# Writing out every engine loop of a transformer program on one Trainium2 core

## The chip, the core and the metric

The program runs on one core of one Trainium2 chip. A core has TensorE (PE; its weight loads are listed as PEld), VectorE (DVE), ScalarE (ACT), GpSimd (POOL) and SyncE (SP). Each runs its own instruction stream through a sequencer of its own and meets the others at semaphores. DMAs are issued here by SP, and for gathered rows by POOL. The metric is the time of one execution on the device, in microseconds.

## What is computed

Four layers over x of shape (4, 1024, 128), each as `x = x + layernorm(layer(layernorm(x)))`:

```python
# 1: causal attention, 16 heads of 8, rotary q and k
scores = jnp.where(causal, -jnp.inf, jnp.einsum('bhqd,bhkd->bhqk', q, k) * scale)
out = jnp.einsum('bhqk,bhkd->bhqd', jax.nn.softmax(scores, axis=-1), v)
# 2: 8 experts, each row goes to the one of highest affinity
h = jax.nn.relu(_layernorm(xs, ln_g[e], ln_b[e]) @ w1[e].T + b1[e]);  ye = xs + h @ w2[e].T + b2[e]
# 3: attention with one head of 128, scores scaled by bands of their sigmoid before the softmax
attn = jax.nn.softmax(sps_pro(jnp.einsum('bsd,btd->bst', q, k) * SCALE), axis=-1)
# 4: row-wise layers and 8 experts with fixed rows (no loops in the kernel)
```

## The kernel before

The kernel is eight stages one after the other, each with a code block per engine: `project_heads`, `causal_attention`, `merge_heads`, `route`, `experts`, `combine_and_project`, `banded_attention` and `rows_and_static_experts`. `route` and the last stage have no loop. The other six loop over batches or tiles with `Fori`, a loop that the engine's sequencer runs itself: it counts in a register, computes from it the addresses and the values that waits compare with, and branches back at the end.

There are four kinds of loop.

- `pairs` (L94) runs a body for two batches at a time. B is 4, so its `Fori` has one trip and then the body once more with a constant; no jump back is taken. SP and DVE of the projection, and DVE, ACT and PE of the merge, use it.
- A plain `Fori(0, B // 2)` has two trips and one jump back: POOL, ACT and PE of the projection (L208, L254, L298), POOL of the merge (L852), PE of the way back (L1298).
- `batches` (L429 in the causal attention, L1383 in the banded one) has three trips and then the body with b = 3 as a constant, on all five engines, or four in the banded stage: two jumps back.
- `rounds` (L1065, experts) has nine trips of four tiles and the tenth round as a constant: eight jumps back.

So in `batches` and `rounds` the last pass of each stage is already the same body with constants instead of registers.

In the causal attention a batch is four groups of four heads, a group is twelve steps. Per step PE makes four score blocks (L491), three banks of scores for the row maxima (L511, L507) and the products with V (L538); ACT takes the exponentials (L620), DVE the maxima (L586), POOL masks the diagonal (L681). Once per group PE turns the maxima (L521). SP loads the next batch's operands while the present one is computed.

In `experts` a tile is 128 rows of one expert. PE turns the rows (L1099), makes the hidden layer (L1107) and the output (L1117); ACT applies relu (L1147); DVE copies the expert's first weights (L1158), scales the rows (L1160) and adds the bias (L1178). The expert number comes from memory: `expert` (L1070) loads it into a register, once per tile on PE and ACT and twice on DVE. That stays.

In the banded attention a row of 128 queries ends with L1548 on DVE.

Of the kernel before, what the change touches and what calls it, by code (L numbers as in the profile page):

```python
# [8 lines left out]
B, S = 4, 1024  # L9
# [83 lines left out]

def pairs(eng, body):  # L94

    with eng.Fori(0, B // 2 - 1) as p:
        body(p, False)
    body(B // 2 - 1, True)

# [15 lines left out]
def project_heads(nc, io, keep):  # L115
# [4 lines left out]
    with ExitStack() as ctx:  # L120
# [15 lines left out]
        s_x, s_w = [m.sem(f"x_loaded{b}") for b in range(B)], m.sem("w_loaded")  # L136
# [18 lines left out]
        @block.sync  # L155
        def _(sp):
            rows = io["x"].rearrange("b (t p) d -> b p t d", p=P)
            for b in range(B):
                sp.dma_start(X[:, b * TB:(b + 1) * TB, :], rows[b]).then_inc(s_x[b], 16)
                if b == 1:  # L160
                    sp.dma_start(W[:, :, :], io["l0_w"][:, 0:5, :]).then_inc(s_w, 16)
                    sp.dma_start(rope[:, :, :], io["rope"]).then_inc(s_w, 16)
            sp.wait_ge(s_c, 7)
            for w, dst in enumerate((Q4, K4)):
                sp.dma_start(dst[9 * HD:P, :, :, :].rearrange("p g h s -> p (g h) s"),
                             pads[9 * HD:P, w, :].unsqueeze(1).broadcast_to([P - 9 * HD, H, S])).then_inc(s_pad, 16)
            for h in range(2):
                sp.sem_inc(s_out[h], 32)

            def body(p, last):  # L170
                if last:

                    sp.wait_ge(s_out[0], 64)
                    load_operands(sp, io, keep, 0, 0)
                for h in range(2):
                    b = 2 * p + h
                    for w, dst in enumerate(("q_parts", "k_parts")):
                        sp.wait_ge(s_p3, 2 * b + w + 1)
                        sp.dma_start(io[dst][:, bass.ds(b, 1), :, :].rearrange("i b r s -> r (b i) s"),
                                     split[:, h, w, :, :]).then_inc(s_out[h], 16)  # L180

            pairs(sp, body)
            sp.wait_ge(s_pad, 32)
            for h in range(2):
                sp.wait_ge(s_out[h], 32 * (B // 2) + 32)

        @block.gpsimd
        def _(pool):
# [18 lines left out]
            done(pool.memset(Vone[:, :, :, :, HD:HD + 1], 1.0), 10)  # L207
            with pool.Fori(0, B // 2) as p:  # L208
                for h in range(2):
# [11 lines left out]
        def _(dve):  # L221
# [23 lines left out]

            with dve.Fori(0, B // 2 - 1) as p:
                pair(p, s_x[0:2])
            pair(B // 2 - 1, s_x[2:4])

        @block.scalar  # L250
        def _(act):
            act.sem_inc(s_vk, 1)
            act.sem_inc(s_r1, 2)
            with act.Fori(0, B // 2) as p:  # L254
                def keep_xnT(h):
# [38 lines left out]
        def _(pe):  # L294
            pe.sem_inc(s_tr, 2)
            pe.wait_ge(s_c, 2)
            pe.wait_ge(s_w, 32)
            with pe.Fori(0, B // 2) as p:  # L298
                def turned(h):
# [87 lines left out]
def causal_attention(nc, io, keep):  # L387
# [10 lines left out]
    with ExitStack() as ctx:  # L398
# [29 lines left out]

        def batches(eng, body):  # L429

            with eng.Fori(0, B - 1) as b:
                body(b, False)
            body(B - 1, True)

        @block.sync
        def _(sp):
# [32 lines left out]

            batches(sp, body)  # L470
            sp.wait_ge(s_is, 1)
# [6 lines left out]
        def _(pe):  # L478
# [86 lines left out]

            batches(pe, body)

        @block.vector
        def _(dve):
# [34 lines left out]

            batches(dve, body)
            dve.wait_ge(s_sums, 16)
# [3 lines left out]
        def _(act):  # L610
# [36 lines left out]

            batches(act, body)

        @block.gpsimd  # L650
        def _(pool):
# [52 lines left out]

            batches(pool, body)

# [6 lines left out]
def merge_heads(nc, io, keep):  # L713
# [3 lines left out]
    with ExitStack() as ctx:  # L717
# [23 lines left out]
        s_yn, s_x, s_xn, s_xh = m.sem("y_normed"), m.sem("x_updated"), m.sem("xn_ready"), m.sem("xn_kept_steps")  # L741
# [36 lines left out]
        def _(dve):  # L778
# [44 lines left out]

            pairs(dve, body)

        @block.scalar
        def _(act):
# [19 lines left out]

            pairs(act, body)

        @block.gpsimd  # L850
        def _(pool):
            with pool.Fori(0, B // 2) as p:  # L852
                for h in range(2):
# [4 lines left out]
                for h in range(2):  # L858
                    b = 2 * p + h
# [10 lines left out]
        def _(pe):  # L870
# [24 lines left out]

            pairs(pe, body)

# [136 lines left out]
def experts(nc, io, keep):  # L1034
# [4 lines left out]
    with ExitStack() as ctx:  # L1039
# [23 lines left out]
        ROUNDS = MAXTILES // RING  # L1063

        def rounds(eng, body):  # L1065
            with eng.Fori(0, ROUNDS - 1) as k:
                body(k, False)
            body(ROUNDS - 1, True)

# [4 lines left out]
        def _(sp):  # L1074
# [12 lines left out]

            rounds(sp, body)
            for r in range(RING):
# [3 lines left out]
        def _(pe):  # L1093
# [38 lines left out]

            rounds(pe, body)

        @block.scalar
        def _(act):
# [12 lines left out]

            rounds(act, body)  # L1150

        @block.vector
        def _(dve):
# [26 lines left out]

            rounds(dve, body)


def combine_and_project(nc, io, keep):
# [5 lines left out]
    with ExitStack() as ctx:  # L1190
# [11 lines left out]
        s_g = [m.sem(f"rows_back{b}") for b in range(B)]  # L1202
# [24 lines left out]
        def _(dve):  # L1227
# [30 lines left out]
            assert B == 4  # L1258
            pairs(dve, lambda p, last: pair(p, s_g[2:4] if last else s_g[0:2]))

        @block.scalar
        def _(act):
# [28 lines left out]

            pairs(act, body)

        @block.tensor
        def _(pe):
            pe.sem_inc(s_tr, 2)
            pe.wait_ge(s_w, 32)
            with pe.Fori(0, B // 2) as p:  # L1298
                for h in range(2):
                    b = 2 * p + h  # L1300
# [43 lines left out]
def banded_attention(nc, io, keep):  # L1344
# [4 lines left out]
    with ExitStack() as ctx:  # L1349
# [32 lines left out]

        def batches(eng, body):  # L1383
            with eng.Fori(0, B - 1) as b:
                body(b, False)
            body(B - 1, True)

# [5 lines left out]
        def _(sp):  # L1393
# [18 lines left out]
            sp.dma_start(keep["next_b_rows"][:], io["next_b"].rearrange("(a d) -> a d", a=1).broadcast_to([P, D])).then_inc(s_fw, 16)  # L1412
            batches(sp, body)
            sp.wait_ge(s_fw, 80)

        @block.tensor
        def _(pe):
# [40 lines left out]

            batches(pe, body)

        @block.scalar
        def _(act):
# [39 lines left out]

            batches(act, body)

        @block.vector
        def _(dve):
# [74 lines left out]

            batches(dve, body)

# [538 lines left out]
```

## Time and profile before

| what | value |
|---|---|
| time, median of 3 runs | 1252.93 us (1251.18 to 1258.09) |
| the profiled execution's own time | 1252.17 us |
| its span, first to last instruction | 1250.5 us |
| busy PE / DVE / ACT / POOL | 74% / 66% / 55% / 22% |
| mean granted clock of TensorE | 0.861 |

The page of the profile gives shares over the whole span. The stages follow each other with little overlap (causal attention about 90 to 597 us, experts 743 to 838, banded attention 939 to 1119), so what a stage is limited by is read in its own stretch: the windows view gives busy times and granted clock of a stretch, the timeline view single instructions, and the view of one source line the instructions of the sequencers (marked q behind the engine's name), which count as busy nowhere. The time that a stage takes per group or tile is read as the distance of an instruction that comes once in each.

### The profile page before, as it was taken

The numbers are of one execution on the slowest core, as the hardware profiler recorded it, in microseconds if no ns is written. First come the engines' busy times: TensorE is split into PE (matmuls) and PEld (weight loads), VectorE is DVE, ScalarE is ACT, GpSimd is POOL, SyncE is SP. The second block draws the span as 40 slices with busy tenths as digits, with TensorE's granted clock in tenths as the row PEclk, the third lists the DMA queues.
The fourth block names the chain that finished last, engine by engine and source line by source line (L and its number), as shares of the span: only waits on it lengthen the run. The fifth ranks groups of instructions, "written<-read, shape, count | busy, mean of one in ns | idle before, by whom it ended". The sixth has DMA issues, their size and how long they took to land. (4 is left out here: it accounts for less than half of the span.)

```text
span 1250.5 us, 22538 instructions
## 1 busy us (share of the span) xinstructions
PE 923.1 (74%) x5995; PEld 532.6 (43%) x6043; DVE 822.0 (66%) x2095; ACT 687.3 (55%) x1410; POOL 275.3 (22%) x355
## 2 busy tenths in 40 slices
PE   5548999899989999998133019970665999967875
PEld 3223344334434444432133018960332767656754
DVE  6649688768877888770486204435736899977734
ACT  2330777767767777777011005540336899955764
POOL 3450222212222222222044440007100000002221
PEclk9777899989999999999665559995777999987987
DMA  9433022202221111000720311221004000000001
GB/s 216 151 113 103 9 62 73 72 30 73 75 64 50 63 57 57 23 19 27 208 102 16 99 47 55 59 57 50 14 0 160 13 13 15 8 3 1 2 17 51
DMA packets 50807, 72.77 MB, mean 58 GB/s; under 512 B 7836, under 2 KB 36124, under 8 KB 47772
## 3 DMA queue, kind: packets, MB, share of 16 engines
q1 hardware_dynamic: 48668, 67.44, 17.7%
q0 software_dynamic: 2048, 4.20, 1.2%
q8 instruction: 47, 0.77, 0.3%
q14 instruction: 44, 0.36, 0.1%
HBM read 41.08 MB, written 24.38 MB: 52 GB/s over the span
## 5 line engine op out<-in xcount | busy, mean ns | idle before, releaser
L586 DVE TENSOR_REDUCE p_block_max<-p_sq 128x4 f32<-128x512 f32 x576 | 362.3, 685 | 95.9 <-PE p_sq L511 95.8
L620 ACT ACTIVATE p_probs<-p_st 128x512 f32<-128x512 f32 (+3 forms) x768 | 333.5, 499 | 117.0 <-PE p_st L491 105.6
L491 PE MATMUL p_st<-q_operands,k_operands 128*128 128x512 bf16 (+3 forms) x721 | 232.4, 329 | 16.3 <-issue 7.8
L511 PE MATMUL p_sq<-k_operands,q_operands 96*128 96x128 bf16 (+3 forms) x1152 | 220.7, 285 | 7.7 <-DVE p_block_max L586 5.5
L538 PE MATMUL p_o_ps<-p_probs,v_with_ones 128*32 128x512 f32 (+3 forms) x1536 | 165.6, 504 | 0.6 <-ACT p_probs L620 0.6
L491 PEld LDWEIGHTS p_st<-q_operands,k_operands 128*128 128x128 bf16 x768 | 73.6, 97 | 174.7 <-ACT p_probs L620 140.7
L511 PEld LDWEIGHTS p_sq<-k_operands,q_operands 96*128 96x128 bf16 x1152 | 102.7, 101 | 72.6 <-DVE p_block_max L586 16.5
L681 POOL TENSOR_SCALAR_AFFINE_SELECT p_probs<-p_probs 128x512 f32<-128x512 f32 x128 | 81.4, 636 | 172.7 <-ACT p_probs L620 169.1
L1147 ACT ACTIVATE p_hT<-p_h_ps,ln_b 128x128 f32<-128x128 f32 x160 | 45.7, 369 | 109.4 <-PE p_h_ps L1107 108.9
L1440 PEld LDWEIGHTS p_y_ps<-VP,p_pT 128*128 128x128 f32 x512 | 61.6, 197 | 33.7 <-ACT p_pT L1484 28.0
L1440 PE MATMUL p_y_ps<-VP,p_pT 128*128 (+1 forms) x512 | 67.6, 287 | 10.4 <-ACT p_pT L1484 5.1
L1469 ACT ACTIVATE p_band_signs<-p_s_ps 128x1024 bf16<-128x1024 f32 x64 | 73.2, 1380 | 0.0
L1423 PE MATMUL p_s_ps<-kT,p_q 128*128 (+1 forms) x128 | 63.5, 621 | 8.4 <-DMA p_q<-qT 4.5
L507 PE MATMUL p_sq<-tri,ident_bf 128*128 128x512 bf16 x128 | 51.7, 404 | 21.0 <-DVEq L593 17.3
L1158 DVE COPY p_w_tile<-w_all 128x512 f32 x40 | 17.1, 428 | 74.3 <-issue 51.2
L1912 POOL TENSOR_TENSOR X<-X,p_yn 128x512 f32<-128x512 f32 (+1 forms) x6 | 9.8, 1633 | 252.4 <-DVE p_yn L1684 252.4
L1511 DVE TENSOR_SCALAR p_band_terms<-p_x 128x1024 bf16<-128x1024 f32 x64 | 41.2, 685 | 32.4 <-ACT p_x L1467 32.4
L1223 POOL DMA_INDIRECT p_back<-sorted_out,pos x32 | 32.3, 1011 | 110.9 <-POOLq L1039 101.5
L538 PEld LDWEIGHTS p_o_ps<-p_probs,v_with_ones 128*32 128x32 f32 x1536 | 30.5, 108 | 59.0 <-issue 28.7
L1099 PE MATMUL p_x_ps<-ident,p_xs 128*128 128x128 f32 x40 | 11.5, 294 | 57.5 <-DMA p_xs<-sorted_in 57.5
L1484 ACT ACTIVATE p_pT<-p_t_ps 128x1024 f32<-128x1024 f32 x32 | 43.9, 1371 | 13.3 <-PE p_t_ps L1432 13.3
L666 POOL CAST p_max_parts<-p_negmax 32x128 bf16<-32x128 f32 x16 | 4.5, 284 | 203.0 <-ACT p_negmax L625 203.0
(220 smaller groups left out, 1512.6 us busy)
## 6 DMA issues: line engine op xcount, KB each, us to landing
q_operands<-q_parts SPq DMA_DIRECT2D x48, 192.0 KB
k_operands<-k_parts SPq DMA_DIRECT2D x48, 192.0 KB
heads_out<-p_o_sb SPq DMA_DIRECT2D x32, 256.0 KB, 2.3
w_all<-in_w SPq DMA_DIRECT2D x2, 2048.0 KB, 15.8
f_w<-in_f_w SPq DMA_DIRECT2D x2, 2048.0 KB, 10.0
q_parts<-p_split SPq DMA_DIRECT2D x4, 768.0 KB, 3.5
k_parts<-p_split SPq DMA_DIRECT2D x4, 768.0 KB, 3.5
sorted_in<-p_zeros SPq DMA_DIRECT2D x1, 2560.0 KB, 10.5
```

What stands on the lines that cost most here:

```text
L491: pe.matmul(st[(GH * s + h) % ST_RING][:, 0:w], K4[:, g, h, kb * P:(kb + 1) * P], Q4[:, g, h, q0:q0 + w], start=True, stop=True).then_inc( ...
L507: pe.matmul(bank[:, :].rearrange("p (k c) -> p k c", c=P), ident_bf[:, :], tri[:, :].unsqueeze(1).broadcast_to([P, 4, P]), start=True, sto ...
L511: mm = pe.matmul(bank[:, at * P:(at + w) * P], Q4[0:96, g, h, qb * P:(qb + 1) * P], K4[0:96, g, h, kb * P:(kb + w) * P], start=(r == 0 and ...
L538: mm = pe.matmul(o_ps[32 * j:32 * j + 32, q0 - c * 512:512], Vone[:, g % 2, kb, j, :], PT[:, s % 3, j, 0:w], start=(kb == 0), stop=(kb == ...
L586: dve.tensor_reduce(slots[:, g % 2, u // len(MAX_BANKS), :, :, :].rearrange("p i k s -> p (i k s)")[:, slot:slot + 3 * step + 1:step], sq[ ...
L620: act.activation(PT[:, s % 3, h, 0:w], st[(GH * s + h) % ST_RING][:, 0:w], ACT.Exp, scale=SCALE).then_inc(s_exp, 1)
L681: pool.affine_select(out=part, in_=part, compare_op=ALU.is_ge, fill=0.0, base=0, pattern=[[0, GH], [1, P]], channel_multiplier=-1).then_in ...
L1147: act.activation(hT[:, r, c, :], h_ps[r % 2][:, c, :], ACT.Relu, bias=small[:, bass.ds(e, 1), 2 + c]).then_inc(s_r, 1)
L1423: mm = pe.matmul(s_ps[i % 2][:, c * 512:(c + 1) * 512], q[:, i % 4, :], kT[:, bass.ds((b + i // TB) * S + c * 512, 512)], start=True, stop ...
L1440: mm = pe.matmul(y_ps[i % 2][:, :], pT[:, i % 2, k, :], VP[:, bass.ds((b + i // TB) * TB + k, 1), :].rearrange("p a d -> p (a d)"), start= ...
L1469: act.activation(signs[:, i % 4, k, :], s_ps[i % 2][:, :], ACT.Sign, scale=SCALE, bias=-bound).then_inc(s_sg, 1)
L1484: act.activation(pT[:, i % 2, :, :], t_ps[:, :, :], ACT.Copy).then_inc(s_pt, 1)
```

## The change

All loops are written out. `pairs`, `batches` and `rounds` become Python loops, and every `with eng.Fori(...)` becomes a Python `for`. Each engine's stream then holds every pass in a row, with constants for addresses and for what waits compare with. Order, tiles, waits and transfers stay as they are; the register arithmetic of the loop counters and the branches go, and the program grows. The DVE of the projection takes the four load semaphores by the pass's number.

```diff
-def pairs(eng, body):
-
-    with eng.Fori(0, B // 2 - 1) as p:
-        body(p, False)
-    body(B // 2 - 1, True)
+def pairs(body):
+
+    for p in range(B // 2):
+        body(p, p == B // 2 - 1)
...
-            with pool.Fori(0, B // 2) as p:
+            for p in range(B // 2):
...
-            with dve.Fori(0, B // 2 - 1) as p:
-                pair(p, s_x[0:2])
-            pair(B // 2 - 1, s_x[2:4])
+            for p in range(B // 2):
+                pair(p, s_x[2 * p:2 * p + 2])
...
-            with act.Fori(0, B // 2) as p:
+            for p in range(B // 2):
...
-            with pe.Fori(0, B // 2) as p:
+            for p in range(B // 2):
...
-        def batches(eng, body):
-
-            with eng.Fori(0, B - 1) as b:
-                body(b, False)
-            body(B - 1, True)
+        def batches(body):
+
+            for b in range(B):
+                body(b, b == B - 1)
...
-            batches(sp, body)
+            batches(body)
...
-        def rounds(eng, body):
-            with eng.Fori(0, ROUNDS - 1) as k:
-                body(k, False)
-            body(ROUNDS - 1, True)
+        def rounds(body):
+            for k in range(ROUNDS):
+                body(k, k == ROUNDS - 1)
...
-            rounds(pe, body)
+            rounds(body)
```

## Rows read from the trace of the kernel before

**Rows 1.** The page: its head, and TensorE's granted clock in 40 slices (tenths).

```profile
span 1250.5 us, 22538 instructions
...
PEclk9777899989999999999665559995777999987987
```

**Rows 2.** Windows: stretch, its us, five engines' busy time, PE's clock, DMA share, GB/s.

```profile
247.40:251.40 4.00, 0.00 (x0) 0.00 (x0) 0.61 (x2) 0.64 (x2) 0.64 (x1) 0.97 0.62 197
251.40:258.00 6.60, 5.92 (x28) 2.50 (x29) 2.42 (x4) 1.87 (x6) 0.64 (x1) 0.50 0.10 31
489.00:493.00 4.00, 3.84 (x36) 1.58 (x36) 3.42 (x6) 1.99 (x8) 1.35 (x3) 1.00 0.60 198
300.00:325.00 25.00, 24.52 (x202) 10.52 (x198) 20.42 (x36) 18.98 (x47) 7.16 (x14) 1.00 0.22 71
```

**Rows 3.** Source line L431, sequencers: count, ns min/median/max, first and last start.

```profile
L431 PEldq COMPARE_BRANCH  x3: 83/3983/4607, 246.7 to 487.4; - x3
...
L431 ACTq COMPARE_BRANCH  x3: 40/45/50, 247.5 to 488.2; - x3
```

**Rows 4.** Timeline of PE, L521, once per group: start us, us, what.

```profile
234.85 0.27 PE L521 MATMUL p_sq<-ident,p_rowmax 128*32 128x128 f32 x1
...
270.79 0.27 PE L521 MATMUL p_sq<-ident,p_rowmax 128*32 128x128 f32 x1
...
355.95 0.27 PE L521 MATMUL p_sq<-ident,p_rowmax 128*32 128x128 f32 x1
...
390.43 0.27 PE L521 MATMUL p_sq<-ident,p_rowmax 128*32 128x128 f32 x1
...
475.58 0.27 PE L521 MATMUL p_sq<-ident,p_rowmax 128*32 128x128 f32 x1
...
532.41 0.27 PE L521 MATMUL p_sq<-ident,p_rowmax 128*32 128x128 f32 x1
```

**Rows 5.** Timeline, 251 to 256 us; in brackets: idle before, and what ended it.

```profile
251.45 0.10 PEld L491 LDWEIGHTS p_st<-q_operands,k_operands 128*128 128x128 bf16 x1 [4.35 <-issue]
...
255.65 1.33 ACT L620 ACTIVATE p_probs<-p_st 128x256 f32<-128x256 f32 x4 [1.52 <-issue]
```

**Rows 6.** Timeline of DVE in the experts, L1178, once per tile.

```profile
751.93 0.29 DVE L1178 TENSOR_TENSOR p_y<-p_y_ps,b_rows 128x128 f32<-128x128 f32 x1 [2.11 <-PE p_y_ps L1117]
...
820.78 0.29 DVE L1178 TENSOR_TENSOR p_y<-p_y_ps,b_rows 128x128 f32<-128x128 f32 x1 [0.40 <-PE p_y_ps L1117]
...
823.33 0.29 DVE L1178 TENSOR_TENSOR p_y<-p_y_ps,b_rows 128x128 f32<-128x128 f32 x1 [0.48 <-PE p_y_ps L1117]
...
829.64 0.29 DVE L1178 TENSOR_TENSOR p_y<-p_y_ps,b_rows 128x128 f32<-128x128 f32 x1 [0.43 <-PE p_y_ps L1117]
...
831.69 0.29 DVE L1178 TENSOR_TENSOR p_y<-p_y_ps,b_rows 128x128 f32<-128x128 f32 x1 [0.38 <-PE p_y_ps L1117]
...
833.60 0.29 DVE L1178 TENSOR_TENSOR p_y<-p_y_ps,b_rows 128x128 f32<-128x128 f32 x1 [0.40 <-PE p_y_ps L1117]
```

**Rows 7.** Timeline of PE in the experts' last round, L1099, once per tile.

```profile
829.33 0.27 PE L1099 MATMUL p_x_ps<-ident,p_xs 128*128 128x128 f32 x1
...
831.23 0.27 PE L1099 MATMUL p_x_ps<-ident,p_xs 128*128 128x128 f32 x1
```

**Rows 8.** Source line L1071, the expert number's load on DVE's sequencer.

```profile
L1071 DVEq TENSOR_LOAD <-tile_expert x80: 298/310/556, 743.6 to 835.5; - x80
```

**Rows 9.** Timeline of DVE in the banded attention, L1548, once per row.

```profile
1048.99 0.34 DVE L1548 SCALAR_TENSOR_TENSOR Y<-p_y_ps,p_inv,p_b_proj 128x128 f32 x1
...
1088.00 0.34 DVE L1548 SCALAR_TENSOR_TENSOR Y<-p_y_ps,p_inv,p_b_proj 128x128 f32 x1
...
1107.50 0.34 DVE L1548 SCALAR_TENSOR_TENSOR Y<-p_y_ps,p_inv,p_b_proj 128x128 f32<-128x128 f32 x1
```

**Rows 10.** Timeline of PE in the projection, its first work of the second pass.

```profile
50.18 1.12 PE L303 MATMUL p_proj<-ident,p_xn 128*128 128x128 f32 x4 [14.38 <-DVE p_xn L231]
```

**Rows 11.** The page's part on DMA queues: packets, MB, share of 16 engines.

```profile
q8 instruction: 47, 0.77, 0.3%
```

## What the change should do, worked out before it was run

> **What bounds the kernel now.** I read the views in this order. The page's head and its row of granted clock first: the clock is full through most of the causal attention and falls in the short dependent stages between [rows 1]. No engine bounds the whole span, so a change to all loops has to be priced stage by stage. Then I looked for what a loop costs where it jumps back: the windows and the timeline around each jump, and the sequencers' own instructions, which count as busy nowhere and are found only under the source line of the loop. Last I used what this kernel offers for nothing: the last pass of `batches` and `rounds` is already written with constants. It is a sample of the changed kernel inside the trace of the old one, so the distance of an instruction that comes once per group or tile, in the looped passes and in the last, prices most of the change directly.
>
> **Causal attention, the two jumps.** After the first jump back PE makes nothing for 4.0 us, though its clock is still granted in full, and then works at half clock for 6.6 us [rows 2]. The weight loads resume after 4.35 us of idle time that no other engine ends ("issue"), and ACT stands once more for 1.52 us in the same way [rows 5]. PE's own branch instruction takes 83 ns at its shortest and 4607 and 3983 ns in the other two cases; ACT's takes about 45 ns [rows 3], yet ACT has only 0.64 us of work in the hole [rows 2]. My reading: the loop body is too long for what the sequencers of PE and ACT hold, so the jump has to wait until the body's start is fetched again. What it costs I read from L521, once per group: the groups with the jumps take 270.79 - 234.85 = 35.94 and 390.43 - 355.95 = 34.48 us; three groups without one, of which the last runs through the end of the third pass where nothing is jumped, take (475.58 - 390.43) / 3 = 28.38 each; the two after it, nearly all constants, (532.41 - 475.58) / 2 = 28.42 each [rows 4]. So the two jumps cost 7.56 + 6.10 = 13.66 us. About 4.0 of the first is the hole and 3.3 the half clock; both go, as the stream runs on. The 0.04 by which the constant groups are longer, over the 13 groups before, takes 0.5 back. Sum: **-13.1 us** (bounds -12.5 and -13.7). What is late next is PE itself, busy 24.52 of 25.00 us in a clean stretch [rows 2]; nothing within a group gets faster, since PE and not the registers set its pace.
>
> Here a rule of the Trainium skill is weighed. The row shows a taken branch that costs PE over 4 us where one not taken costs 83 ns [rows 3]. The Trainium skill ("Advanced Engine Details and Errata", Control Flow Timing) gives a compare-and-branch about 108 ns; by that alone two jumps would be worth a fifth of a microsecond. The Trainium skill ("Runtime: NRT & Kernel Launch", Instruction fetch mechanics) says that a taken branch to a target outside the fetched window stalls until it is fetched; by that rule, the trace agrees, at 4.6 and 4.0 us. The sum above needs neither.
>
> **Experts, eight jumps and the register work of every tile.** Here the jumps are short. But from the first tile's L1178 to that of tile 36, which is the first of the last round, 36 tiles take 831.69 - 751.93 = 79.76 us, 2.216 each; a tile that spans a jump takes 823.33 - 820.78 = 2.55. In the last round, without registers of the loop, one takes 833.60 - 831.69 = 1.91 on DVE [rows 6] and, by PE's transposes, 831.23 - 829.33 = 1.90 [rows 7]. The work of these two tiles is the same as in the loop (both still turn, scale and multiply). Why should a few register instructions count here? DVE asks twice per tile for the expert's number, about 310 ns each before any arithmetic on it [rows 8], so its sequencer has hardly a pause, and PE stands beside it at a similar pace; every register instruction between them falls on the path. Two tiles are a thin sample, and a tile just before them took 831.69 - 829.64 = 2.05 with the end of the loop in it [rows 6]. I take 1.93, nearest to the two clean rows, with a little for the two engines waiting for each other: 36 x (2.216 - 1.93) = **-10.3 us**. Bounds: 1.90 gives -11.4, 2.05 gives -6.0. What is late next is DVE's chain of lookups, then PE's matmuls. The tile loads and stores of SP lose their register work too; they are four tiles ahead and stay hidden.
>
> **Banded attention.** A looped batch is 8 rows in 1088.00 - 1048.99 = 39.01 us, 4.876 each, jump included; in the constant pass 4 rows take 1107.50 - 1088.00 = 19.50, 4.875 each [rows 9]. Worth **0**. DVE's own work covers registers and jumps. If that cover were gone the jumps would show as they do in the experts.
>
> **Projection, merge, way back.** One jump at most, or none at all (`pairs` has one trip). PE's jump in the projection lies in a pause of 14.38 us, which DVE ends [rows 10]. I take these together, with the counters' setup, as **-0.5 us**; bounds +0.5 and -1.5, as no row isolates them: a handful of register instructions per pass on chains that hand over some twenty times.
>
> **The sum.** 1252.17 (own time of the profiled execution) - 13.1 - 10.3 - 0.5 = 1228.3. The median of the runs shown is 0.76 higher, 1252.93, so the forecast is **1229.0 us**.
>
> **What the change adds.** The program is longer, and passes that repeated what a sequencer held are now fetched. The queue that fetches in blocks of 16 KB brought 47 of them already [rows 11], and while it streams, in a clean stretch, PE does not stand [rows 2]; the experts' and the banded loops were not tested in this way. I cost it at nothing: the cover is the distance by which a straight stream can be read ahead.
>
> **The rivals.**
> - *The handshake keeps the experts slow.* PE and DVE wait for each other, the two clean tiles rode on a lead, and the pace stays near 2.2, less what the jumps cost: a tile with a jump takes 2.55 against a mean of 2.216 [rows 6], some 0.3 x 8 = 2.7 us. Then 1252.93 - 13.1 - 2.7 - 0.5 = 1236.6. For it: the thin sample. Against it: both engines' rows give the same 1.90. Chance 0.10.
> - *The hole is not the jump but the operand transfer beside it.* DMA is 62% busy in the hole. Then attention stays as it is: 1252.93 - 10.3 - 0.5 = 1242.1. Against it: at the end of the third pass DMA is 60% busy again, at 198 GB/s against 197, nothing is jumped, and PE is busy 3.84 of 4.00 us [rows 2]. Chance 0.03.
> - *The loops are worth only their few instructions*, which other work hides, and the last pass differs for another reason: about 1252, no change. This is also the case in which the change does not do what it says. The branch of 4607 ns speaks against it [rows 3]. Chance 0.02.
> - *Slower: straight code stalls at its own fetches.* Blocks of loops that used to be held (DVE, POOL and SP in the attention, all engines in the experts and the banded attention) come late, in the middle of work. One such stall costs 1.5 us if it is like ACT's [rows 5], and 7.56 if it stops PE and drops the clock like the first jump [rows 4]. It decides the sign from 24 / 7.56, over three of the large kind, or 16 of the small; with 20 small and one large, 1229.0 + 30 + 7.6 = 1266.6. For it: the lines of ACT's wait show that a fetch can be late just after a jump. Against it: between jumps the same streams ran from 270.79 to 355.95, 85 us, in three groups of 28.39 [rows 4]. Chance 0.03; for a few such stalls that only eat part of the gain (1238 to 1246) another 0.03.
>
> **How the numbers follow.** My forecast, 1229.0, has 0.76. Together with the rivals 0.97; the other 0.03 is for a gain larger than the sum of the ends. The bounds of the terms added give 1252.93 - (13.7 + 11.4 + 1.5) = 1226.3 and 1252.93 - (12.5 + 6.0 - 0.5) = 1234.9; that is the likeliest case's own range. With the rival of the experts in it the range is **1225 to 1238**, holding over 8 in 10. A measurement of this kernel can tell about 0.5% (6 us) from no change. Faster by more than that: 0.94. Within it: 0.03, the third rival and part of the last. Slower: 0.03.
>
> **What would show each step right or wrong.** In the profile after: L521 comes every 28.4 us through all four batches, the hole of 4 us is gone, and no window of the attention after its start has a clock under 1.00. L1178 comes every 1.90 to 1.95 us in the experts and the stage ends 10 us sooner relative to its start. L1548 still comes every 4.88 us. The stages without a jump worth anything keep their lengths within a microsecond. Pauses of 1 to 4 us ended by "issue" in the middle of a stage, which were not there before, would make the prediction wrong, as would an experts' pace over 2.05.

## The result and the profile after

| what | before | after |
|---|---|---|
| median of 4 runs each, same chip | 1253.85 us (1251.18 to 1258.09) | 1221.97 us (1220.97 to 1223.46) |
| ratio | | 0.9744, 95% interval 0.9713 to 0.9775 |
| the profiled execution's own time | 1252.17 us | 1222.94 us |

The kernel is faster by 2.6%; the forecast was 1229.0 us, 1.9%, and the range ended at 1225. Three more comparisons of the same changed kernel, on three chips, gave 0.9780, 0.9804 and 0.9794 (below). Lines of the changed kernel stand 3 to 5 lower: L521 is L518, L1178 is L1174, L1099 is L1095, L1548 is L1543.

The page after, its head, granted clock and instruction queues (to [rows 1, 11]):

```profile
span 1221.2 us, 18683 instructions
...
PEclk9776899999999999999665559985776999987988
...
q8 instruction: 50, 0.82, 0.3%
q14 instruction: 47, 0.39, 0.1%
```

The execution has 3855 instructions fewer (22538 - 18683). What the queue q8 fetches hardly grows: 50 blocks where there were 47.

Windows after (columns as in [rows 2]): twelve groups of the attention, the two stretches in which the first jump stood, and 15 tiles of the experts. Behind them stands a window of the experts before:

```profile
206.81:547.58 340.77, 333.81 (x2646) 139.23 (x2680) 275.31 (x462) 259.66 (x613) 85.74 (x168) 1.00 0.17 56
247.40:251.40 4.00, 4.00 (x42) 2.04 (x41) 3.46 (x7) 2.86 (x10) 1.27 (x2) 1.00 0.56 182
251.40:258.00 6.60, 6.44 (x56) 2.88 (x55) 5.69 (x11) 5.58 (x13) 1.03 (x2) 1.00 0.10 35
776.86:805.55 28.69, 28.69 (x257) 28.57 (x256) 15.65 (x45) 17.14 (x62) 0.00 (x0) 1.00 0.26 71
```

```profile
760.00:790.00 30.00, 30.00 (x232) 27.16 (x231) 14.20 (x42) 16.01 (x56) 0.00 (x0) 1.00 0.21 59
```

Where PE made nothing for 4.0 us and then ran at half clock for 6.6 us [rows 2], it is busy 4.00 of 4.00 and 6.44 of 6.60 us at the full clock. In the experts the weight loads now fill the time: 28.57 of 28.69 us, where they filled 27.16 of 30.00.

Timeline of PE after, once per group (to [rows 4]):

```profile
206.81 0.27 PE L518 MATMUL p_sq<-ident,p_rowmax 128*32 128x128 f32 x1
235.25 0.27 PE L518 MATMUL p_sq<-ident,p_rowmax 128*32 128x128 f32 x1
263.69 0.27 PE L518 MATMUL p_sq<-ident,p_rowmax 128*32 128x128 f32 x1
...
349.01 0.27 PE L518 MATMUL p_sq<-ident,p_rowmax 128*32 128x128 f32 x1
...
377.45 0.27 PE L518 MATMUL p_sq<-ident,p_rowmax 128*32 128x128 f32 x1
...
547.58 0.27 PE L518 MATMUL p_sq<-ident,p_rowmax 128*32 128x128 f32 x1
```

From the second to the fourteenth every group takes 28.44 us, also where the jumps stood (the first takes 31.43, the last distance is 27.93, as before the change). The groups are counted from 0; from group 3 to group 15 it is 547.58 - 206.81 = 340.77 us. Before it was 560.34 - 206.01 = 354.33:

```profile
206.01 0.27 PE L521 MATMUL p_sq<-ident,p_rowmax 128*32 128x128 f32 x1
...
560.34 0.27 PE L521 MATMUL p_sq<-ident,p_rowmax 128*32 128x128 f32 x1
```

Timeline of DVE after, in the experts (to [rows 6]) and in the banded attention (to [rows 9]):

```profile
738.22 0.29 DVE L1174 TENSOR_TENSOR p_y<-p_y_ps,b_rows 128x128 f32<-128x128 f32 x1 [2.16 <-PE p_y_ps L1113]
...
773.10 0.29 DVE L1174 TENSOR_TENSOR p_y<-p_y_ps,b_rows 128x128 f32<-128x128 f32 x1 [0.62 <-PE p_y_ps L1113]
774.97 0.29 DVE L1174 TENSOR_TENSOR p_y<-p_y_ps,b_rows 128x128 f32<-128x128 f32 x1 [0.37 <-PE p_y_ps L1113]
...
805.55 0.29 DVE L1174 TENSOR_TENSOR p_y<-p_y_ps,b_rows 128x128 f32<-128x128 f32 x1 [0.39 <-PE p_y_ps L1113]
807.45 0.29 DVE L1174 TENSOR_TENSOR p_y<-p_y_ps,b_rows 128x128 f32<-128x128 f32 x1 [0.39 <-PE p_y_ps L1113]
...
1023.04 0.34 DVE L1543 SCALAR_TENSOR_TENSOR Y<-p_y_ps,p_inv,p_b_proj 128x128 f32<-128x128 f32 x1
...
1062.03 0.34 DVE L1543 SCALAR_TENSOR_TENSOR Y<-p_y_ps,p_inv,p_b_proj 128x128 f32<-128x128 f32 x1
```

36 tiles take 807.45 - 738.22 = 69.23 us, 1.923 each, for 79.76 before. A batch of the banded attention takes 1062.03 - 1023.04 = 38.99 us, for 39.01.

Where the 29.2 us between the two profiled executions went: attention 13.6, experts 10.5, and 5.1 in everything else, forecast at 0.5. Of these, 2.9 lie in the last stage, whose code is the same: its second half takes 45.39 us before and 42.50 after (windows in the last section). Another 1.5 lie between the last tile of the experts and the first row of the banded attention, which stand 134.91 us apart before and 133.44 after.

### The profile page after: what moved, and what is told of

Read it like the earlier page. It is cut to its first block and busy times, and to the rows that moved or that the text cites. A ratio compares the mean times of both kernels' runs of the same rounds, so it can differ in the third digit from the quotient of the medians.

```text
span 1221.2 us, 18683 instructions
## 1 busy us (share of the span) xinstructions
PE 906.0 (74%) x5995; PEld 525.9 (43%) x6042; DVE 822.0 (67%) x2094; ACT 683.8 (56%) x1408; POOL 275.0 (23%) x355
## 5 line engine op out<-in xcount | busy, mean ns | idle before, releaser
L1435 PE MATMUL p_y_ps<-VP,p_pT 128*128 128x128 f32 x512 | 67.5, 287 | 10.4 <-ACT p_pT L1479 4.7
L1418 PE MATMUL p_s_ps<-kT,p_q 128*128 128x512 f32 x128 | 63.6, 622 | 8.5 <-DMA p_q<-qT 6.9
L1095 PE MATMUL p_x_ps<-ident,p_xs 128*128 128x128 f32 x40 | 11.5, 287 | 57.3 <-DMA p_xs<-sorted_in 57.3
## 6 DMA issues: line engine op xcount, KB each, us to landing
sorted_in<-p_zeros SPq DMA_DIRECT2D x1, 2560.0 KB, 10.5
```

The source lines that it names most:

```text
L1418: mm = pe.matmul(s_ps[i % 2][:, c * 512:(c + 1) * 512], q[:, i % 4, :], kT[:, bass.ds((b + i // TB) * S + c * 512, 512)], start=True, stop ...
L1435: mm = pe.matmul(y_ps[i % 2][:, :], pT[:, i % 2, k, :], VP[:, bass.ds((b + i // TB) * TB + k, 1), :].rearrange("p a d -> p (a d)"), start= ...
```

## Experiments

The kernels of one table ran on the same chip, but for e17 and e18, which ran together on another. "36 tiles" is the distance of L1178 from the first tile to tile 36; "groups 3 to 15" that of L521.

### The change in three parts, and whole again

The three undo the change for all stages but the ones that they are named after. The first writes out `causal_attention` alone, the second `experts` alone, the third the other four stages; the fourth is the changed kernel.

```diff
 def causal_attention(...):          # e1 only
-            with eng.Fori(0, B - 1) as b:
-                body(b, False)
-            body(B - 1, True)
+            for b in range(B):
+                body(b, b == B - 1)
 def experts(...):                   # e2 only
-            with eng.Fori(0, ROUNDS - 1) as k:
-                body(k, False)
-            body(ROUNDS - 1, True)
+            for k in range(ROUNDS):
+                body(k, k == ROUNDS - 1)
```

> Only the three-trip loops of the causal attention are written out, on all five engines; everything else is as before. Theory (the two jumps of PE and ACT cost the time): 13.1 to 13.7 us faster than before, L521 every 28.4 us throughout, no hole and no fall of the clock at the third of the stage. Rival (the hole is the operand transfer beside the jump): no change. A second question is the 5 us that the whole change brought beyond the sum: if they come from the pattern of the clock in the last stage, whose code is untouched, this run may show them or not, and the ratio may lie anywhere from 13 to 17 us.

> Only the loop of the experts is written out, on all engines. Theory: the pace of L1178 goes from 2.216 to 1.92 us per tile and the time falls by 10.3 to 10.8 us. Rival (handshake keeps the pace): 3 us.

> Projection, merge, way back and banded attention written out; causal attention and experts keep their loops. By the forecast 0.5 us faster (bounds 0.5 slower to 1.5 faster). Rival, which would explain what the forecast missed: the small loops are worth 4 to 5 us (the way back alone 1.5 us, by the distances in the trace after the change, and 3 us in the last stage). If it gives 0 to 1 us, the miss came from none of the loops but from the clock.

> The changed kernel once more, for a second profile of the same code. In the first one the last stage, whose code nobody touched, took 2.9 us less between its chunks 8 and 15 than before the change. If the clock's pattern there is chance, this profile may show it 3 us longer or shorter for the same code; if it follows from the change, the same 42.5 us stand here again and the 45.4 us stand in the runs with loops left.

| kernel | median, us | ratio (95%) | groups 3 to 15 | 36 tiles |
|---|---|---|---|---|
| attention only | 1234.56 | 0.9854 (0.9823 to 0.9884) | 340.77 | looped |
| experts only | 1241.97 | 0.9918 (0.9892 to 0.9943) | 357.10 | 71.17 |
| the other four | 1254.02 | 1.0022 (1.0009 to 1.0035) | 356.46 | looped |
| everything, again | 1225.08 | 0.9780 (0.9741 to 0.9818) | 340.77 | 69.17 |

Against 1251.41 us of the kernel before on this chip the ratios give -18.3, -10.3 and +2.8 us, -25.8 together; the whole has -27.5. So the parts add up and two stages carry the gain. The other four, expected between 1.5 us faster and 0.5 slower, came out slower by 2.8 us, with an interval of 1.1 to 4.4. Three more numbers were not as worked out. The attention brings more than the 13.1 to 13.7 expected (its interval is 14.5 to 22.1): its groups 3 to 15 took 356.46 and 357.10 us in the two kernels that left it looped, 15.7 and 16.3 above 340.77, where the profile on which the forecast rests had 13.56. The experts alone took 1.977 us per tile (71.17 / 36) in their profile, not 1.92. And the same kernel's time moved by 3 us between two sets of runs.

### Which engine's jump costs the attention

Here `batches` gets an argument, and single engines are written out:

```diff
-        def batches(eng, body):
+        def batches(eng, body, written_out=False):
+            if written_out:
+                for b in range(B):
+                    body(b, b == B - 1)
+                return
...
-            batches(pe, body)
+            batches(pe, body, True)
```

> In the causal attention only PE's three-trip loop is written out; ACT, DVE, POOL and SP still jump back. In the trace before the change ACT took up its loop again 6.0 and 4.7 us after its own branch, PE 4.6 and 4.0 us after its branch began. Theory: both sequencers stand side by side, each waiting for its own body's start, so with PE cured ACT still stands: L521 across the jumps stays 3 to 7 us over 28.4 and less than half of the 13.6 us is gained. Rival: the hole is PE's alone and ACT was only idle behind it: 28.4 to 29 us throughout, all 13.6 us gained.

> In the causal attention only ACT's loop is written out. Theory: PE's branch still takes 4 us or more and the clock falls; 5 to 7 us over 28.4 remain at each jump, 1 to 4 us gained in all. Rival: ACT's return sets the end of the hole, and PE's wait hides behind it: all gained.

> PE's and ACT's loops of the causal attention written out; DVE, POOL and SP still jump back, with bodies of 306, 210 and 114 instructions between their jumps, against PE's 2196 and ACT's 470. Theory: only the long bodies wait, so L521 comes every 28.4 us throughout and all 13.6 us are gained. Rival (any jump of any engine costs): 2 us or more remain.

> The kernel before once more, for a second profile: how far do the cost of the two jumps (13.66 us in the first profile) and the stretch between chunks 8 and 15 of the last stage (45.4 us) move in the same code? If the clock's pattern is chance, the latter stands anywhere from 41.3 to 45.4 us.

| written out | one run, us | the two groups with a jump | groups 3 to 15 |
|---|---|---|---|
| PE | 1252.16 | 36.23, 37.03 | 356.72 |
| ACT | 1246.57 | 35.27, 34.66 | 354.44 |
| PE and ACT | 1234.27 | 28.44, 28.44 | 340.91 |
| none | 1248.79 | 36.40, 35.26 | 355.20 |

Another single run of the kernel before took 1251.62 us on this chip. The branches, with only PE written out (source line of the loop, and ACT's first work of the second batch, behind the first jump, timeline):

```profile
L435 ACTq COMPARE_BRANCH  x3: 40/45/50, 248.6 to 492.2; - x3
```

```profile
254.65 0.38 ACT L624 ACTIVATE p_probs<-p_st 128x256 f32<-128x256 f32 x1 [5.49 <-issue]
```

With only ACT written out, and with both (there DVE, POOL and SP still jump):

```profile
L435 PEldq COMPARE_BRANCH  x3: 83/4243/4367, 246.8 to 487.4; - x3
```

```profile
L435 DVEq COMPARE_BRANCH  x3: 50/56/72, 247.7 to 475.2; - x3
L435 POOLq COMPARE_BRANCH  x3: 40/50/54, 249.2 to 476.7; - x3
L435 SPq COMPARE_BRANCH  x3: 40/45/59, 249.4 to 476.9; - x3
```

Two engines stall at the same jump, side by side. PE's stall shows in the branch itself. ACT's does not: its branch takes 45 ns and the engine then stands for 5.5 us. Either stall alone costs nearly as much as both. With PE written out the two groups are still 7.8 and 8.6 us too long (3 to 7 were expected), with ACT written out 6.8 and 6.2; only both together give the 14 us. The loops of DVE (306 instructions between two jumps), POOL (210) and SP (114) cost nothing that shows in a group; those of ACT (470) and PE (2196) stall.

The queues of instructions show that code is fetched there. Blocks brought in the whole execution by the kernel before (e8), with PE of the attention written out (e5) and with ACT (e6), from their pages:

```profile
q8 instruction: 47, 0.77, 0.3%
q14 instruction: 44, 0.36, 0.1%
```

```profile
q8 instruction: 39, 0.64, 0.2%
q14 instruction: 44, 0.36, 0.1%
```

```profile
q8 instruction: 47, 0.77, 0.3%
q14 instruction: 35, 0.29, 0.1%
```

Only PE's change moves q8 and only ACT's moves q14 in these three, so q8 brings PE's code and q14 ACT's (among others). In e8 ACT branches at 248.56 us, a block on q14 starts at 252.60, and ACT's sequencer goes on at 254.57; two more, at 255.20 and 257.33, stand about ACT's second pause. PE branches at 247.69, and its blocks start at 248.72 and 251.78. With PE written out no block starts on q8 within 10 us of the jump; with ACT written out one is left on q14, at 249.82. So these two loops spared no fetching: written out, PE's code needs 8 blocks fewer and ACT's 9 fewer. The packets of these blocks take 1.0 to 1.2 us on q8 and 0.5 on q14, much less than the stalls of 3.3 to 6 us. Whether the operand transfer beside the jump, with the DMA 62% busy [rows 2], lengthens the wait was not tested.

The Trainium skill ("Runtime: NRT & Kernel Launch", Instruction fetch mechanics) says that a taken branch whose target is outside the fetched window waits for the fetch of the target; the trace agrees, with 4.2 to 4.4 us on PE and 5.5 us on ACT.

### Register work or jumps in the experts

The same argument for `rounds`: DVE alone, then PE alone. The third kernel keeps the registers and takes away six of the eight jumps of each engine. The fourth is the changed kernel with one of DVE's two lookups.

```diff
-            rounds(dve, body)
+            rounds(dve, body, True)
...
-            with eng.Fori(0, ROUNDS - 1) as k:
-                body(k, False)
+            with eng.Fori(0, (ROUNDS - 1) // 3) as k:
+                for j in range(3):
+                    body(3 * k + j, False)
...
-                e = expert(dve, i)
+                e = number[i] = expert(dve, i)
...
-                    e = expert(dve, i)
+                    e = number[i]
```

> In the experts only DVE's loop is written out; PE, ACT and SP still jump back and compute registers. In e2, with all of them written out, a tile takes 1.92 us on average against 2.22. Theory: DVE's sequencer, with its two lookups per tile, set the pace, so most of the 0.29 us per tile goes with it: 1.95 to 2.02 us. Rival (PE's 215 ns jumps and its register work set it): 2.15 to 2.2 us.

> In the experts only PE's loop is written out. Theory (DVE sets the pace): 2.15 to 2.22 us per tile, at most 2 us gained in all. Rival (PE sets it): 1.95 to 2.0 us.

> The experts' loop stays, but a pass holds three rounds (12 tiles), so each engine jumps back twice instead of eight times, while register work per tile stays. It splits the 0.29 us per tile into jumps and register work. Theory by the long tile at each jump (2.55 against a mean of 2.216, some 0.3 us per jump): six jumps fewer give 1.5 to 2.5 us, and about 8 of the 10.5 us belong to the register work. Rival (the jumps are the cost): 7 us or more. With bodies of about 200 instructions on DVE and ACT and 590 on PE nothing should stand at the jumps left as it does in the causal attention.

> The changed kernel, and on DVE the expert's number of a tile is loaded once and kept in a register for its second use two tiles later, so one of the two lookups per tile goes. Theory: DVE's sequencer is still what is late next with the loops written out; without the second lookup (some 0.55 us of sequencer time with its arithmetic) PE's 17 matmul instructions at 0.1115 us remain, 1.90 us per tile against 1.92, so 0.5 to 1 us in all. Rival: PE was already the bound and nothing moves.

DVE's L1178 in the two kernels with one engine written out (there L1182), the first tile and tile 36, DVE first:

```profile
756.26 0.29 DVE L1182 TENSOR_TENSOR p_y<-p_y_ps,b_rows 128x128 f32<-128x128 f32 x1 [2.06 <-PE p_y_ps L1121]
...
831.57 0.29 DVE L1182 TENSOR_TENSOR p_y<-p_y_ps,b_rows 128x128 f32<-128x128 f32 x1 [0.38 <-PE p_y_ps L1121]
```

```profile
755.18 0.29 DVE L1182 TENSOR_TENSOR p_y<-p_y_ps,b_rows 128x128 f32<-128x128 f32 x1 [2.85 <-PE p_y_ps L1121]
...
834.54 0.29 DVE L1182 TENSOR_TENSOR p_y<-p_y_ps,b_rows 128x128 f32<-128x128 f32 x1 [0.56 <-PE p_y_ps L1121]
```

| kernel | one run, us | 36 tiles | per tile |
|---|---|---|---|
| DVE written out | 1247.79 | 75.31 | 2.092 |
| PE written out | 1248.44 | 79.36 | 2.204 |
| three rounds per jump | 1253.06 | 79.26 | 2.202 |
| everything, one lookup on DVE | 1233.82 | 74.87 | 2.080 |

A single run of the kernel before took 1249.15 us on this chip; single runs of one kernel differ by some us, so the tiles are compared and not the times.

Six jumps fewer bring 0.5 us in 36 tiles, less than the 1.5 to 2.5 expected. Tile by tile the six places without a jump do become shorter, by 1.6 us together, each from 2.55 or a little more down to 2.27 to 2.32 us. One other tile takes 3.08 us where it took 2.10: there PE waits 0.89 us for the load of the rows, beside a block on q8, which is the subject of the next part. So a jump costs 0.27 us, eight of them some 2.2 of the 10.5 us, and the rest, about 8, is by subtraction the work on registers.

DVE alone brings 4.5 of the 10.5 us (7.1 to 9.6 by the pace expected) and PE alone 0.4; the rest comes only when all are written out. With DVE written out its idle time before this line, all of it ended by PE, is 26.2 us, for 21.9 in the kernel before, so it then stands waiting for PE. Which pair suffices was not tried.

The single lookup turned out the other way than expected: slower. Most of its tiles took 1.90 us, but six took 2.5 to 3.3. The view of the tile `xs`, of this kernel, experts only:

```profile
its engine sat idle before it (us, times) until:
  DMA p_xs<-sorted_in: 9.2, 12
```

PE and its weight loads, counted here together, sat idle for the load of the rows, which my prediction had put down as hidden.

### The late loads

In `experts` SP issues the load of tile i + 5 behind the store of tile i, which waits for DVE's result. It is thus issued not four tiles ahead, as written in the forecast, but 2.8 us before PE wants it, and it lands after 1.9 us. The edit moves it two tiles forward, as soon as PE has turned the tile that held its buffer:

```diff
+            def load(t):
+                sp.wait_ge(s_tr, t - RING + 1)
+                sp.dma_start(xs[:, t % RING, :], ...).then_inc(s_ld[t % RING], 16)
+
+            load(RING)
+            load(RING + 1)
...
-                    if not last:
-                        sp.wait_ge(s_tr, i + 1)
-                        sp.dma_start(xs[:, r, :], ...).then_inc(s_ld[r], 16)
+                    if i + RING + 2 < MAXTILES:
+                        load(i + RING + 2)
```

> All stages written out as in the changed kernel; in the experts SP issues the load of a tile's rows two tiles earlier (ahead of the store that it used to stand behind). In the profile of the changed kernel 32 of 38 tiles take 1.90 us or less and three take 2.14 to 2.24, each next to a 16 KB instruction fetch. Theory (a fetch of PE's code holds up the load of a tile's rows, which is issued only 2.8 us before PE needs it and lands in 1.9): no tile takes over 2.05 us, 36 tiles take 68.4 to 68.7 us in place of 69.2, and the kernel gains 0.5 to 0.8 us, at the edge of what can be told. Rival (PE itself stands while its code is fetched): the same three to five tiles stay long, 69.2 us.

> The kernel of the single lookup on DVE, with the tile loads two tiles earlier as well. With one lookup six of its 36 tiles took 2.5 to 3.3 us, and PE waited for the load of the rows in 6 places, 4.0 us in all. Theory (late loads beside PE's instruction fetches): the six long tiles vanish, the pace goes from 2.080 to 1.90 us, 36 tiles take 68.4 us in place of 74.9, and the kernel comes out 6 us below the single lookup alone and level with or up to 1 us below the changed kernel. Rival (the single lookup itself changes the meeting of DVE and PE for the worse): the pace stays at 2.05 or more.

> The changed kernel once more, on the same chip and in the same rounds as the others. Its medians were 1222.0 and 1225.1 so far. If these differ by chance only (the pattern of TensorE's clock in the last stage, 42.5 and 45.4 us in the two profiles), this one lies between 1220 and 1226, the ratio between 0.974 and 0.979. If the first was the exception, it lies at 1225 to 1229, as forecast.

> Causal attention and experts written out, all other stages looped as before. The single experiments gave ratios of 0.9854 and 0.9918 for these two and 1.0022 for the rest. If the parts add up, this kernel is at 0.977 and up to 2.8 us faster than the one with everything written out. Rival (the other stages gain 0.5 us or more, as forecast): it is 0.5 to 3 us slower than that one. Attention from group 3 to group 15 takes 340.8 us, the pace of the experts is 1.92 to 1.98.

> The kernel with all stages written out and the tile loads two tiles earlier, a second time, in the same rounds as the changed kernel below. Theory (16 KB instruction fetches delay tile loads that are issued 2.8 us ahead, in some executions in six tiles, in others in none): its experts take 68.9 to 69.3 us for 36 tiles in every profile, and its median lies 0 to 3.5 us below the changed kernel's, by how many executions of that one meet the six tiles. Rival (the early load is worth nothing to the kernel; the ratio 0.9778 against 0.9804 before was the spread of single executions): the two medians come out the other way round or within 0.5 us with the profile of the changed kernel showing a pace over 2.0.

> The changed kernel a fourth time. Profiles so far: pace of the experts 1.923, 1.921 and 2.017 us, medians 1222.0, 1225.1 and 1226.3 us. Theory: the profile falls in one of the two kinds again, about 69.2 us for 36 tiles without a wait for a load, or about 72.6 with six; the median lies in 1221 to 1227 us. A pace between these or over 2.05 would speak against two kinds.

| kernel | median of 5, us | ratio (95%) | 36 tiles |
|---|---|---|---|
| e13 everything, loads early | 1223.86 | 0.9778 (0.9759 to 0.9796) | 68.98 |
| e14 one lookup, loads early | 1223.16 | 0.9777 (0.9755 to 0.9799) | 69.25 |
| e15 everything | 1226.34 | 0.9804 (0.9779 to 0.9829) | 72.60 |
| e16 attention and experts | 1228.56 | 0.9823 (0.9808 to 0.9838) | 70.06 |
| e17 everything, loads early | 1222.65 | 0.9774 (0.9759 to 0.9788) | 68.99 |
| e18 everything | 1222.73 | 0.9794 (0.9771 to 0.9816) | 72.02 |

e15's median lies a little above the 1220 to 1226 us that it was expected in. Its profile shows what the six long tiles of the single lookup were: the changed kernel, with both lookups, has them too in this profile. Timeline of e15 around the first:

```profile
742.19 0.44 SPq L1080 DMA_DIRECT2D p_xs<-sorted_in  x1
...
745.30 0.29 DVE L1174 TENSOR_TENSOR p_y<-p_y_ps,b_rows 128x128 f32<-128x128 f32 x1 [0.39 <-PE p_y_ps L1113]
...
745.64 0.14 PEld L1095 LDWEIGHTS p_x_ps<-ident,p_xs 128*128 128x128 f32 x1 [0.67 <-DMA p_xs<-sorted_in]
...
747.91 0.29 DVE L1174 TENSOR_TENSOR p_y<-p_y_ps,b_rows 128x128 f32<-128x128 f32 x1 [1.11 <-PE p_y_ps L1113]
```

The load issued at 742.19 is the one that PE waits for at 745.64, 3.45 us later, and the tile takes 747.91 - 745.30 = 2.61 us. The record of the instruction queue q8 has blocks of 16 KB that start at 743.4, 753.7, 765.9, 778.0, 789.8 and 802.1 us; the six transposes that wait start at 745.64, 756.04, 767.97, 780.10, 792.07 and 804.26, each 2.1 to 2.3 us behind a block. The loads' time to landing, in e15 and in e14, where they are issued earlier (view of the tile `xs`, experts only):

```profile
its engine sat idle before it (us, times) until:
  DMA p_xs<-sorted_in: 6.2, 11
...
DMA to landing us min/median/max: 1.8/1.9/3.6
```

```profile
L1077 SPq DMA_DIRECT2D p_xs<-sorted_in x33: 430/432/1484, 739.7 to 801.0; - x33
its engine sat idle before it (us, times) until:
who waited for it (us, times):
...
DMA to landing us min/median/max: 1.8/1.9/3.8
```

A load that shares its time with a block lands up to 1.7 us late (3.6 for 1.9), more than the 0.9 us that it has. In e14 one lands after 3.8 us and nobody waits for it. Whether loads meet blocks in this way differs between executions of one kernel, as far as the records tell by how blocks and loads fall together: the four profiles of the changed kernel have 69.23, 69.17, 72.60 and 72.02 us, two of each kind. With the loads two tiles earlier all three profiles have 68.98 to 69.25 (68.4 to 68.7 was expected; what is left is in the last section), and the single lookup goes from 74.87 to 69.25. So the lookup was innocent, and it brings nothing either: DVE's lookups are not the limit.

Whether the early load makes the kernel faster is not settled. Its two ratios lie 0.0026 and 0.0020 below those of its neighbours, with intervals that overlap. In the second pair the medians are 0.08 us apart, 1222.65 and 1222.73, while the profile of the changed kernel has the six late loads: that is what the rival of e17 had asked for. The stage is shown to gain, the kernel is not. The 3 us that the early load takes off two profiles in four would be about 1.5 us in the mean, an estimate.

e16 went as its rival had it, and speaks, weakly, against what the part by part group said of the other four stages: with these still looped the kernel had 2.2 us more than e15, where e3 had them 2.8 us slower written out. The two do not fit one price; what the four stages are worth lies within 3 us on either side of nothing.

## Why the prediction missed

The measured 1221.97 us lies 7.0 below the forecast of 1229.0 and 3 below the range. The two large terms held, the rest of the sum did not. Between the two profiled executions 23.9 us were forecast (1252.17 - 1228.3) and 29.2 measured: attention 13.6 for 13.1, experts 10.5 for 10.3, everything else 5.1 for 0.5. The other 1.7 us of the 7.0 are the distance of these two executions from the medians that the forecast was made and measured with (1252.17 for 1252.93, 1222.94 for 1221.97).

- **The step that failed: everything else.** "Projection, merge, way back" stood in the sum at -0.5 with a bound of -1.5, and the stages that the change doesn't touch stood in it at nothing, without a look at how far they move by themselves. Measured were 5.1 us. 2.9 of them lie in the second half of the last stage, the same code in both: over the twenty profiles it took 39.6 to 45.4 us, and the profile before had it at 45.39, the long end. This part is chance and no gain of the change. The other 2.2 us are not shown to be the change's either. The stretch from the experts to the banded attention took 132.6 to 134.6 us in nine profiles with its loops written out and 132.9 to 136.9 in eleven with them, 133.5 and 134.4 in the mean. e3 measured +2.8 us for these stages, and e16 against e15 about -2.
- **The attention's jumps.** Read as 13.66 us, -13.1 in the sum, bounds -12.5 and -13.7; measured 13.6 between the two profiles. Inside the bounds here, but the bounds were too narrow: they were made of one execution's two jumps. Over the eight profiles of the experiments that kept all or part of the jumps, groups 3 to 15 took 354.31 to 357.41 us where 340.77 is left: 13.5 to 16.6 us. The profile of before, 13.56, is at the cheap end. The account of the hole was short too: of the 7.56 us I gave 4.0 to the hole, read on PE, and took ACT's 1.52 us [rows 5] for an afterthought, where ACT's own stall, begun behind a branch of 45 ns, is the longer of the two.
- **The 0.5 taken back** was right: constant groups take 28.44 and not 28.38 to 28.39 us. With ACT alone written out they do already.
- **Experts.** 1.93 us per tile forecast, 1.923 and 1.921 measured in two profiles, -10.5 for -10.3; 2.016 and 2.001 in the other two, which makes -7.2 and -7.7. The two clean tiles were a fair sample of an execution without late loads. Two remarks on the way were wrong. Next in line is not DVE's chain of lookups but PE's weight loads (28.57 of 28.69 us), then the tile loads. And these did not stay hidden: in two profiles of four they cost 3 us.
- **Banded attention.** 0 forecast; 38.99 us for 39.01 per batch.
- **Pauses in straight code.** Pauses of 1 to 4 us ended by "issue", named as the sign of a stall, did not stop PE in the attention. One of 1.66 us stands before the weight loads at 136.3 us; PE's matmuls run on beside it, and the group keeps its length.
- **The rivals.** The handshake (1236.6) falls with the 1.92 us per tile; the operand transfer (1242.1) with the window at 247.4, where DMA is 56% busy at 182 GB/s and PE doesn't stand. "Only a few instructions" (1252) falls with e1. Straight code that stalls (1266.6) did not occur as priced. A small relative of it did, a fetch that delays not the engine but a load beside it. Its premise, that loops which used to be held are now fetched, is borne out by the experts: with them alone written out (e2) the pages count 52 blocks for 47 on q8 and 51 for 44 on q14.

The later repeats bring the changed kernel nearer to the forecast: all 18 runs have a median of 1223.4 us (1220.97 to 1230.99), and the three later ratios, 0.978 to 0.980, stand against 1229.0 / 1252.93 = 0.981. The low end of the range, 1225 / 1252.93 = 0.9777, lies just below all three. So that the first comparison fell outside was in part its luck, at the favourable end of the spread; the forecast was still a little too high by all four.

## What to carry to other kernels

A loop's price is in its sequencers: look under the loop's source line for the branch, and then at the first work of each engine behind it, as two engines can stall at the same jump and removing one alone shows nothing. A constant last pass is a sample of the unrolled code, and served here to price both large terms; for the bounds compare several executions, also of the stages that the change leaves alone, and give those a term in the range. Count the lead of a prefetch from its issue in the trace, not from the depth of its ring: a load queued behind a store leads by what the store leaves.

## What the runs showed that I had not expected

**TensorE's clock in untouched code.** The windows of the second half of the last stage (chunks 8 to 15), in the kernel before and in the changed kernel's first, second and fourth profile:

```profile
1186.95:1232.34 45.39, 36.36 (x153) 28.87 (x152) 15.97 (x66) 26.39 (x59) 7.69 (x5) 0.85 0.08 24
```

```profile
1160.95:1203.45 42.50, 33.47 (x153) 27.04 (x152) 15.93 (x66) 26.40 (x59) 7.69 (x5) 0.92 0.09 25
```

```profile
1161.58:1206.96 45.38, 36.37 (x153) 28.88 (x152) 15.98 (x66) 26.38 (x59) 7.69 (x5) 0.85 0.08 24
```

```profile
1163.54:1203.18 39.64, 30.61 (x154) 25.25 (x152) 15.90 (x66) 26.40 (x59) 7.69 (x5) 1.00 0.10 28
```

DVE's, ACT's and POOL's busy time is the same to 0.1 us, and the length follows the granted clock: 39.64 us at 1.00, 42.50 at 0.92, 45.38 at 0.85. PE's busy time grows by as much as the stretch, from 30.61 to 33.47 and 36.37 us. The clock falls to its lower level once in the first profile, twice in the second and not at all in the fourth, in the same instructions. What sets it off was not found.

**An engine's fetch that delays a load.** The 16 KB blocks bring PE's code in time, but a 64 KB load beside one lands in up to 3.6 us in place of 1.9. The Trainium skill ("Runtime: NRT & Kernel Launch", Instruction fetch mechanics) calls the cost of crossing such a block mostly hidden; for PE the trace agrees, and for its neighbour on the DMA engines it doesn't, at 3 us in six tiles.

**A small pause in DVE's own stream.** Three tiles per 36, ten apart, take 2.14 to 2.25 us in the changed kernel, with the loads early as well (in e15 and e18 a late load makes the third of them longer). In the first of them in e13 DVE's sequencer stands 0.4 us in the middle of a lookup, where it otherwise takes 0.03. That it is DVE's code being fetched was not tested.
